# The last batch's fourth stage in tiles and PSUM banks of its own, without its load of rows, and a new order of every engine's calls

## The diff under test

For the last batch (7) alone, the fourth stage works in other memory:

- rows: in x (which still holds this batch's x1 rows from its first normalisation) in place of x2, so that the load bring_x1(7) is dropped
- y, sqb, kk: in KV[0], KV[1], KV[2]; xc and sxc: in xa and sx; statistics in stats, mv and rstd
- PSUM: PB in place of PC

The waits of its calls change accordingly. The lists of calls of all engines are in a new order, from the first batch to the last, the order of the weights' loads among them.

```diff
+        last = B - 1
+        y_of = [y] * last + [KV[:, 0, :]]
+        sq_of = [sqb] * last + [KV[:, 1, :]]
+        kk_of = [kk] * last + [KV[:, 2, :]]
+        rows_of, xc_of, sxc_of = [x2] * last + [x], [xc] * last + [xa], [sxc] * last + [sx]
+        stats_of, mv_of, rstd_of = [stats2] * last + [stats], [mv2] * last + [mv], [rstd2] * last + [rstd]
+        PZ = [PC] * last + [PB]
...
             def c_turn_y(c, t):
                 pe.wait_ge(yn_ready, TT * c + t + 1)
-                if c:
+                if c == last:
+                    pe.wait_ge(gate_ready, 2 * B)
+                elif c:
                     pe.wait_ge(ff_scaled, TT * (c - 1) + t + 1)
...
             def c_x2(c, t):
-                dve.wait_ge(x1_back, 16 * (c + 1))
+                if c < last:
+                    dve.wait_ge(x1_back, 16 * (c + 1))
+                else:
+                    dve.wait_ge(x_in, 16 * B)
                 dve.wait_ge(wo_mm, TT * c + t + 1)
-                dve.tensor_tensor(x2[:, t, :], PC[:, t * C:(t + 1) * C], x2[:, t, :], ALU.add).then_inc(x2_ready, 1)
+                dve.tensor_tensor(rows_of[c][:, t, :], PZ[c][:, t * C:(t + 1) * C], rows_of[c][:, t, :], ALU.add).then_inc(x2_ready, 1)
...
-                bring_x1(7)
                 store(7)
```

TensorE's list at its end:

```diff
                 c_receptance(6, 1, 1)
+                b_reads(7, 0)
+                b_reads(7, 1)
+                c_turn_y(7, 0)
                 c_value(6, 0, 0)
-                c_value(6, 0, 1)
-                b_reads(7, 0)
-                c_value(6, 1, 0)
-                c_value(6, 1, 1)
-                c_turn_y(7, 0)
-                b_reads(7, 1)
+                c_turn_y(7, 1)
                 c_wo(7, 0, 0)
-                c_turn_y(7, 1)
                 c_wo(7, 0, 1)
                 c_wo(7, 1, 0)
                 c_wo(7, 1, 1)
+                c_value(6, 0, 1)
                 c_turn(7, 0)
                 c_turn(7, 1)
+                c_value(6, 1, 0)
+                c_value(6, 1, 1)
                 c_key(7, 0)
                 c_key(7, 1)
                 c_key(7, 2)
+                c_receptance(7, 0, 0)
                 c_key(7, 3)
-                c_receptance(7, 0, 0)
                 c_receptance(7, 0, 1)
```

ScalarE's list has c_sig(6), the tanh of batch 6, behind all eight b_expand calls of batch 7 in place of between them, and VectorE's list has both c_out(6) calls behind c_shift(7). A piece of TensorE's list in the middle, as an example of the rest:

```diff
                 c_value(3, 0, 0)
-                a_first_mixes(6, (xa_ready, 35))
+                a_first_mixes(6, (av_ready, 92))
                 c_value(3, 0, 1)
-                b_visit(5, 0, (mix_scaled, 62))
                 c_value(3, 1, 0)
                 c_value(3, 1, 1)
                 c_turn_y(4, 0)
                 c_turn_y(4, 1)
-                b_visit(5, 1)
+                b_visit(5, 1, (mix_scaled, 62))
                 a_decay(6)
```

More of the change, by code:

```diff
@@ L150, in build_xattn_rwkv @@
         MIX_COL = [[0, 1, 2, 3]] * 4 + [[0, 1, 0, 1]]
-        rr = xc[:].rearrange("p c t -> p (c t)")[:, 0:F]
+        rr_of = [t[:].rearrange("p c t -> p (c t)")[:, 0:F] for t in xc_of]
         krow = prod[:, 0:TT]
@@ L690, in c_key @@
                         pe.wait_ge(w_sq["fWk"], 16)
-                columns_tile(PC, mt, sq_w["fWk"], cols(sqb[:]), fk_mm, xk2_ready, [CT * c + kt + 1 for kt in range(CT)])
+                columns_tile(PZ[c], mt, sq_w["fWk"], cols(sq_of[c][:]), fk_mm, xk2_ready, [CT * c + kt + 1 for kt in range(CT)])
             def c_receptance(c, t, part):
@@ L698, in c_receptance @@
                 pe.wait_ge(xr2_ready, CT * c + 2 * part + 2)
-                rows_part(PC, t, part, sq_w["fWr"], sxc, fr_mm)
+                rows_part(PZ[c], t, part, sq_w["fWr"], sxc_of[c], fr_mm)
             def c_value(c, t, part):
@@ L706, in c_value @@
                         pe.wait_ge(w_sq["fWv"], 16)
-                rows_part(PC, t, part, sq_w["fWv"], cols(kk[:]), fv_mm)
+                rows_part(PZ[c], t, part, sq_w["fWv"], cols(kk_of[c][:]), fv_mm)
             def setup(s):
@@ L746, in program @@
                 a_key(0, 1)
+                a_key(0, 2)
+                a_key(0, 3)
+                a_mix(0, 4, (mix_scaled, 8))
+                a_wa(2)
+                a_value(0, 0)
+                a_value(0, 1)
+                a_value(0, 2)
+                a_turn(1, (mix_scaled, 10))
+                a_x1(2)
+                a_value(0, 3)
                 a_phi_g(3, 0)
+                a_receptance(0, 0)
+                a_receptance(0, 1)
                 a_phi_g(3, 1)
[L749 to L753, removed]
-                a_theta(3)
[L755 to L761, removed]
+                a_receptance(0, 2)
+                a_receptance(0, 3)
+                a_att(3)
+                a_theta(3)
+                a_gate(0, 0)
                 a_wa(3)
-                a_receptance(0, 3)
-                a_gate(0, 0)
                 a_gate(0, 1)
@@ L772, in program @@
                 a_att(4)
+                a_theta(4)
+                a_ranks(1)
+                a_wa(4)
                 b_visit(0, 1)
-                a_ranks(1)
-                a_theta(4)
-                a_wa(4)
+                a_x1(4)
                 a_first_mixes(1, (av_ready, 6))
-                a_x1(4)
-                b_visit(0, 2, (mix_scaled, 12))
                 a_phi_g(5, 0)
@@ L785, in program @@
                 a_theta(5)
-                a_mix(1, 2, (av_ready, 10))
                 a_key(1, 0)
                 a_wa(5)
+                a_mix(1, 2, (av_ready, 10))
+                a_x1(5)
                 b_visit(0, 3, (mix_scaled, 16))
-                a_x1(5)
                 a_key(1, 1)
                 a_key(1, 2)
+                a_phi_g(6, 0)
+                a_phi_g(6, 1)
                 b_visit(0, 4)
-                a_phi_g(6, 0)
+                a_value(1, 0)
                 a_key(1, 3)
+                a_value(1, 1)
@@ L796, in program @@
                 b_turn_k(0)
-                a_phi_g(6, 1)
                 b_turn_v(0)
+                a_value(1, 2)
                 a_mix(1, 3, (av_ready, 18))
+                a_att(6)
+                a_value(1, 3)
+                b_sums(0, 0)
+                a_mix(1, 4, (mix_scaled, 18))
                 a_theta(6)
-                a_att(6)
-                a_mix(1, 4, (mix_scaled, 18))
-                b_sums(0, 0)
+                b_sums(0, 1)
                 a_wa(6)
-                a_value(1, 0)
@@ L904, in program @@
                 c_key(1, 0)
+                c_key(1, 1)
                 b_visit(2, 4, (mix_scaled, 36))
+                c_key(1, 2)
                 a_value(3, 0)
+                b_turn_k(2)
+                a_mix(3, 3, (av_ready, 54))
+                b_turn_v(2)
                 a_value(3, 1)
-                b_turn_k(2)
-                b_turn_v(2)
                 a_value(3, 2)
                 a_value(3, 3)
-                a_mix(3, 3, (av_ready, 54))
+                a_mix(3, 4, (mix_scaled, 38))
                 b_sums(2, 0)
-                c_key(1, 1)
-                a_mix(3, 4, (mix_scaled, 38))
-                b_sums(2, 1)
                 a_receptance(3, 0)
                 a_receptance(3, 1)
+                b_sums(2, 1)
+                a_turn(4, (mix_scaled, 40))
                 a_receptance(3, 2)
                 a_receptance(3, 3)
-                a_turn(4, (mix_scaled, 40))
-                c_key(1, 2)
+                c_key(1, 3)
                 a_gate(3, 0)
@@ L1127, in program @@
                 a_value(7, 1)
+                a_value(7, 2)
+                b_sums(6, 0)
+                c_turn(5, 0)
+                c_turn(5, 1)
                 a_mix(7, 3, (mix_scaled, 76))
-                b_sums(6, 0)
-                c_turn(5, 1)
-                a_value(7, 2)
                 b_sums(6, 1)
                 a_value(7, 3)
+                a_mix(7, 4, (mix_scaled, 78))
                 a_receptance(7, 0)
                 a_receptance(7, 1)
+                a_receptance(7, 2)
+                a_receptance(7, 3)
                 c_key(5, 0)
                 c_key(5, 1)
-                a_mix(7, 4, (mix_scaled, 78))
-                a_receptance(7, 2)
-                a_receptance(7, 3)
                 b_reads(6, 0)
@@ L1384, in c_xc @@
                 act.wait_ge(z2_turned, TT * c + t + 1)
-                if c:
+                if c == last:
+                    act.wait_ge(mix_ready, 10 * B)
+                elif c:
                     act.wait_ge(ff_scaled, TT * c)
                 if t == 0:
-                    act.activation(xc[:, :, 0:1], shift[:, c, 0, :].unsqueeze(2), ACT.Copy).then_inc(xc_ready, 1)
+                    act.activation(xc_of[c][:, :, 0:1], shift[:, c, 0, :].unsqueeze(2), ACT.Copy).then_inc(xc_ready, 1)
                 for ct in range(CT):
-                    act.activation(xc[:, ct, 1 + t * P:1 + (t + 1) * P], PC[:, t * C + ct * P:t * C + (ct + 1) * P], ACT.Identity,
+                    act.activation(xc_of[c][:, ct, 1 + t * P:1 + (t + 1) * P], PZ[c][:, t * C + ct * P:t * C + (ct + 1) * P], ACT.Identity,
                                    bias=vec("ln2_b", ct), scale=vec("ln2_w", ct)).then_inc(xc_ready, 1)
```

(230 more changed lines are left out.)

468 lines of the change are left out of this document (224 added, 244 removed).

## The computation

```python
# layer 0
theta, phi, g = conv1x1(x), conv1x1(ctx), conv1x1(ctx)
x1 = x + batchnorm(conv1x1(((theta @ phi) / n) @ g))
# layer 1, time mix
xa = ln(x1); sx = shifted(xa) - xa
m  = tanh((xa + sx * maa_x) @ maa_w1) @ maa_w2          # five mixes: w, k, v, r, g
w  = exp(-exp(time_decay + tanh(xw @ decay_w1) @ decay_w2))
r, k, v, gate = xr @ Wr.T, xk @ Wk.T, xv @ Wv.T, silu(xg @ Wg.T)
s_new = k v^T + w * s;  out = r (faaaa * k v^T + s)      # along the rows, 32 heads of 16
x2 = x1 + (groupnorm(out) * gate) @ Wo.T
# layer 1, channel mix
xc = ln(x2); sxc = shifted(xc) - xc
rr = sigmoid((xc + sxc * fmaa_r) @ fWr.T)
kk = square(relu((xc + sxc * fmaa_k) @ fWk.T))
out = x2 + rr * (kk @ fWv.T)
```

## Baseline

| what | value |
|---|---|
| time, median of 3 runs | 789.03 us (788.64 to 789.10) |
| the profiled execution's own time | 790.49 us |
| its span | 788.7 us |
| TensorE (PE) busy | 736.4 us, 93% |
| VectorE (DVE) busy | 598.1 us, 76% |
| ScalarE (ACT) busy | 385.2 us, 49% |
| GpSimd (POOL) busy | 299.1 us, 38% |
| mean granted TensorE clock | 0.986 |
| DMA, mean over the span | 46 GB/s |

### Its profile

The page is one execution under the profiler, slowest core; times in us unless marked ns, Lnnn a source line. Parts: engine busy times, 40 slices in busy tenths (PEclk is TensorE's granted clock), DMA queues, the critical chain, the costliest instruction groups (busy, mean ns, idle before and its releaser), DMA issues. The chain is left out here.

```text
span 788.7 us, 15956 instructions
## 1 busy us (share of the span) xinstructions
PE 736.4 (93%) x6362; PEld 492.7 (62%) x6362; DVE 598.1 (76%) x1118; ACT 385.2 (49%) x763; POOL 299.1 (38%) x297
## 2 busy tenths in 40 slices
PE   7899999996999989999999999999998899998867
PEld 5578657872687457845785568746775567455443
DVE  2674697768967998799877898788778989797441
ACT  1223225653268435653577228833584368328512
POOL 3231463108620583148322751076314931650000
PEclk9999999998999999999999999999999999999979
DMA  9662223202000100001000100010000100000100
GB/s 295 231 228 74 81 81 108 108 13 69 2 28 1 43 13 29 2 1 54 28 2 2 37 18 29 1 54 2 1 2 1 54 2 2 26 28 2 54 1 27
DMA packets 17737, 36.15 MB, mean 46 GB/s; under 512 B 2560, under 2 KB 4096, under 8 KB 17664
## 3 DMA queue, kind: packets, MB, share of 16 engines
q1 hardware_dynamic: 14624, 33.30, 12.3%
q10 hardware_dynamic: 3040, 1.84, 0.8%
HBM read 26.75 MB, written 8.39 MB: 45 GB/s over the span
## 5 line engine op out<-in xcount | busy, mean ns | idle before, releaser
L2543 POOL TENSOR_TENSOR xmix<-xmix,xa 128x512 f32<-128x512 f32 x80 | 97.8, 1244 | 181.1 <-DVE xmix L1796 181.0
L2565 POOL TENSOR_TENSOR prod<-R,KV 128x512 f32<-128x512 f32 x96 | 107.5, 1150 | 37.2 <-PE CHPA L608 20.5
L1364 ACT ACTIVATE st<-av,half 32x512 f32<-32x512 f32 x64 | 74.6, 1165 | 9.1 <-DVE av L1923 7.7
L1881 DVE TENSOR_TENSOR av<-CHPA,KV 128x512 f32<-128x512 f32 (+1 forms) x128 | 73.1, 613 | 4.5 <-PE CHPA L608 4.2
L1796 DVE SCALAR_TENSOR_TENSOR xmix<-CHPA,chan,sx 128x256 f32<-128x256 f32 x128 | 53.0, 476 | 20.0 <-PE PB L511 10.2
L530 PE MATMUL PC<-sqb,sq_fWk 128*128 128x256 f32 x256 | 64.0, 404 | 4.3 <-DVE sqb L1989 4.3
L678 PE MATMUL PC<-sq_Wo,y 128*128 128x512 f32 x128 | 60.9, 616 | 6.2 <-DVE y L1959 6.2
L530 PE MATMUL PB<-xmix,sq_Wk 128*128 128x256 f32 x256 | 60.0, 384 | 1.0 <-ACT W L1263 1.0
L1898 DVE TENSOR_REDUCE yred<-av 128x64 f32<-128x512 f32 (+1 forms) x96 | 60.9, 675 | 0.1
L537 PE MATMUL PC<-sq_fWv,kk 128*128 128x512 f32 x128 | 59.4, 602 | 1.4 <-ACT xc L1410 1.4
L530 PEld LDWEIGHTS PC<-sqb,sq_fWk 128*128 128x128 f32 x256 | 50.1, 201 | 15.6 <-DVE sqb L1989 5.9
(11 more groups left out here) (163 smaller groups left out, 1341.3 us busy)
## 6 DMA issues: line engine op xcount, KB each, us to landing
x<-x_rows SPq DMA_DIRECT2D x15, 512.0 KB, 3.3
x<-in_x SPq DMA_DIRECT2D x8, 512.0 KB, 3.8
x_rows<-x SPq DMA_DIRECT2D x8, 512.0 KB, 2.9
out_x<-x SPq DMA_DIRECT2D x8, 512.0 KB, 3.1
y<-in_ctx SPq DMA_DIRECT2D x7, 512.0 KB, 6.1
sq_Wv<-in_square SPq DMA_DIRECT2D x1, 1024.0 KB, 13.4
sq_Wk<-in_square SPq DMA_DIRECT2D x1, 1024.0 KB, 16.3
sq_Wo<-in_square SPq DMA_DIRECT2D x1, 1024.0 KB, 6.0
```

The source lines that it names most:

```text
L1364: act.activation(st[dst:dst + 32, :, q // 2, :, lo:lo + S], blocks, ACT.Copy, scale=half[src, 0:1]).then_inc(st_ready, 1)
L1881: dve.tensor_tensor(by_pair(dst, h), by_pair(CHPA[:, ct * CHUNK:ct * CHUNK + nb * h * h], h), value, ALU.mult).then_inc(av_ready, 1)
L2543: pool.tensor_tensor(m, m, xa[:, ct:ct + 2, 1:L + 1], ALU.add).then_inc(mix_ready, 1)
L2565: pool.tensor_tensor(by_pair(prod[:, ct, :], h), r, k, ALU.mult).then_inc(prod_pool, 1)
```

## A guess before measuring

TensorE was taken to bound the kernel, busy 736 of 788.7 us. Gains of 4.5 us at the last batch's end (3 order, 1.5 clock) and 1.5 us ahead of it gave 783.0 us, range 779.0 to 787.3.

## On the chip

Change in run time: -1.7%.

The changed kernel took 776.15 us (median of 4 runs, 774.04 to 777.13) beside 789.06 us for the kernel before: ratio 0.9834, 95% interval 0.9811 to 0.9857, so 12.9 us (11.3 to 14.9) faster.

What follows compares the result with a forecast made beforehand.

Steps and rivals of the forecast that it cites:

- the tail: Last batch's serial end: key 2 to 4 us sooner by call order, up to 1.8 by TensorE's clock; 4.5 us summed.
- A new order can only win back idle time: Whole kernel: TensorE is busy at nearly full clock, so reordering calls can win back only its idle time, about 52 us.
- The reordered middle: Calls ahead of the last batch's end: idle spread over many short waits, not priceable, given 1.5 us gain, plus or minus 3.
- Store, load and PC: Batch 7's path: batch 6's row store (4.91 us), x1 load (3.23 us) and the wait for PC go; alone buys little.
- The other side: Middle: shuffled VectorE and ScalarE order makes TensorE wait 0.8 us a batch, ending at 791.5 us; chance of slower 0.06.

## Review

### Why the prediction missed

The prediction was 783.0 us with a range of 779.0 to 787.3; the kernel took 776.15. It was a sum of two terms, 4.5 us for the tail behind the last batch's state and 1.5 us for the new order ahead of it. The direction and the mechanism of the tail were right, its size was 2 us too small. The step that failed is the other term: the new order ahead of the tail was worth 7.2 us.

The main cause of the gain is the new order of the calls in two places where TensorE stood in front of serial waits, and each place paid twice, in the wait and in TensorE's clock behind it. The first is at 160 to 200 us, where batch 1's first state visits now run ahead of batch 2's mixes. With the changed lists up to 200 us alone the kernel was 5.7 us faster (784.40 beside 790.14), with all changed lists up to the tail 7.2 us (782.98 beside 790.14). The second is the tail behind batch 6's receptance product: with it alone the kernel was 6.4 us faster (783.74 beside 790.14). The sum, 13.6 us, is the measured 12.9 within the intervals. That the first part of the gain comes from 160 to 200 us is read from the trace: with the lists changed up to 200 us TensorE's idle time there fell from 6.8 to 2.8 us and its clock rose from 0.83 to 1.00 in the second half. The waits are the large part there: with matmuls added whose results nothing reads, in the waits of both places, the clock stayed at 1.00, and the stretch between the first two batches' state reads became only 1.0 us shorter, the one behind the last batch's 3.5 us. Which of the changed calls before 200 us are needed stays open: with that one stretch of the lists changed alone the kernel was 6.2 us slower (795.33 beside 789.17).

- **"A new order can only win back idle time."** Wrong, and the prediction itself set 1.5 us for the clock beside it, in the tail alone. TensorE's busy time fell from 736.4 to 729.0 us with the same matmuls. The mean clock of 0.986 was read as nearly full; over 788.7 us it stood for 11 us, nearly all of it in three places: 180 to 200, 290 to 300 and 750 to 770 us. With 18 calls of matmuls added in two of them, whose results nothing reads, no wait removed and no order changed, the kernel was 3.0 us faster.
- **"The reordered middle gives 1.5 us, plus or minus 3, its idle is spread over many short waits."** This is the term that missed: it measured 7.2 us, of which 5.7 us came with the lists up to 200 us. The idle was not spread evenly: TensorE was busy for 5.16 of the 10 us from 180 to 190, more idle than in any other such window between the start-up and the tail, with the clock at 0.78 there and 0.88 in the next ten. The new lists put the visits ahead of the mixes just there. From 200 us to the tail, where no window of 10 us has more than 2.1 us of idle time, the new order is worth 1.4 us.
- **"Store, load and PC (the fourth stage's PSUM) leave the path, which alone buys little."** Right: with the memory changed and every list as before the kernel took 788.88 us beside 790.14, ratio 0.9986 (0.9971 to 1.0001), so that even no gain is not excluded.
- **"The tail gives 3 us by the order and 1.5 us by the clock."** Right in kind, too small by 2: alone it gave 6.4 us. In the changed kernel, from first state read to key it took 22.7 us (forecast 23.3, before 25.1), key, the channel mix's first product, 7.3 us (forecast 8.0, from four groups of 1.99 us, each of which ends a little after the next has begun; before 9.81). With the tail alone the read itself came sooner by 2.1 us (forecast 1), of which 0.9 us was there at batch 1's read already, with the calls of the kernel before and a clock of 0.91 and 0.92 from 180 to 200 in place of 0.78 and 0.88.
- **The other side: "shuffled lists of VectorE and ScalarE make TensorE wait at every batch".** It did not happen with whole lists. It did when only one stretch was changed: the kernel took 795.33 us beside 789.17, as VectorE's new list waited for a product that TensorE's old list had later. The price set on it, 0.8 us in each of 8 batches, would have ended at 790.9 us and not at the 791.5 named.

In windows of 1 us the granted clock of these traces is 1.00 or 0.50, apart from the windows in which it changes, and it fell to 0.50 during or just behind sparse stretches: in the kernel before TensorE was busy for 2.4 of the 5 us ahead of the fall at 182 us. The Trainium skill ("TensorE: Matmul & The Clock Gate", section "What's actually happening") says that a gate on the clock has two states, 1.2 GHz when TensorE has been idle and 2.4 GHz when it has been busy. The traces agree with both levels.

### What to carry to other kernels

Turn a mean clock into microseconds, (1 - clock) x span, and find the windows where it is missing before you call an engine fully used: here 0.986 hid 11 us, nearly all in three places. What falls into idle time costs nothing, so this is what can be won at most: with the clock kept up in two of the places the kernel was 3.0 us faster. Look for the windows with the least busy time of the bounding engine and ask what a new order does in just those; the rest of a long reordering may be worth little, here 1.4 us for some 500 us of work. Lists of several engines are one schedule: moving one stretch of them can cost more, at its edges, than the stretch wins.

### What was not expected of the hardware

- Work whose result nothing reads made the kernel faster, by 3.0 us (ratio 0.9959, 0.9944 to 0.9974), since the clock then stayed at 1.00 through waits that were still there.
- The moment at which the clock falls shifts between executions with the same calls. In the stretch from 180 to 200 the clock was 0.78 and 0.88 in the kernel before, 0.83 and 0.83 with the memory alone, 0.91 and 0.92 with the tail alone; in windows of 1 us it first fell at 182, 186 and 188 us, with the same calls up to there.
- The start is not the same in every execution. In the changed kernel and in the one with the changed lists up to the tail, whose calls there are the same, the first product of theta began at 10.96 and at 13.07 us. The changed kernel's runs spread from 774.04 to 777.13 us; whether the start is the cause of that spread was not tested.
